# The first unit's expert chosen from half of the tokens, and its first steps put ahead of the last tokens' routing

**Profile.** One profiled execution on the slowest core, in us unless ns is written; L12 is line 12 of the kernel. 1 busy time (PEld: TensorE's weight loads), 2 busy tenths in 40 slices (PEclk: granted clock), 3 DMA queues, 4 the chain that ended last, 5 costly groups with the idle time before them and its releaser, 6 DMA issues.

```text
span 3965.6 us, 65637 instructions; the slowest of 8 cores (3928.2 to 3965.6 us)
## 1 busy us (share of the span) xinstructions
PE 3813.6 (96%) x25456; PEld 2202.9 (56%) x25456; DVE 1542.4 (39%) x2945; ACT 1114.8 (28%) x1486; POOL 537.7 (14%) x599
## 2 busy tenths in 40 slices
PE   6999999989849999999999999999999999999998
PEld 4666666544324444444444444667575767667674
DVE  5555555566621221312212122243434343443434
ACT  4555655642210000000000001233232323333232
POOL 1000000001131111111111121211111111111114
PEclk9999999999979999999999999999999999999999
DMA  7343331177989999999998899998888888888886
GB/s 120 51 69 54 57 52 33 28 166 112 193 166 171 169 166 164 170 163 164 165 154 153 153 175 165 190 164 150 152 151 155 155 150 154 149 141 140 139 144 159
DMA packets 88334, 547.70 MB, mean 138 GB/s; under 512 B 11696, under 2 KB 12096, under 8 KB 33216
## 3 DMA queue, kind: packets, MB, share of 16 engines
q0 software_dynamic: 77648, 506.21, 73.6%
q1 hardware_dynamic: 10384, 37.29, 4.5%
HBM read 954.67 MB, written 52.46 MB: 254 GB/s over the span
## 4 chain that ended last, share of the span: by engine, by line
PE 90%; DMA 5%; DVE 1%; issue 1%; ACT 1%; another core or an unknown queue 1%; DVEq 0%; ACTq 0%; POOL 0%; SPq 0%; POOLq 0%
PE py L1564 22%; PE pg L1533 21%; PE pu L1539 21%; PE pp L845 11%; PE pp L852 5%; PE pu L1525 3%; DMA x_d<-xt 3%; PE pu L1515 2%; DMA ob<-x_tm 1%; PE pp L858 1%; PE py L1551 1%; PE pp L997 1%; PE prk L875 0%; DMA xt<-x_tm 0%
## 5 line engine op out<-in xcount | busy, mean ns | idle before, releaser
L1533 PE MATMUL pg<-xs,wsl 128*128 128x512 bf16 (+2 forms) x4096 | 762.6, 339 | 1.5 <-DVE xs L1385 1.1
L1539 PE MATMUL pu<-xs,wsl 128*128 128x512 bf16 (+2 forms) x4096 | 762.0, 339 | 0.0
L1564 PE MATMUL py<-wsl,hb 128*128 128x512 bf16 x3328 | 727.9, 379 | 6.5 <-DVE yac L1452 3.7
L1189 POOL DMA_INDIRECT wsl<-wall,idxw x384 | 369.7, 963 | 2335.5 <-PE pu L1539 1371.6
L1432 DVE TENSOR_TENSOR hb<-tmp,pu 128x256 bf16<-128x256 bf16 (+1 forms) x320 | 177.5, 555 | 1297.5 <-PE pu L1539 1263.2
L1333 ACT ACTIVATE tmp<-pg 128x256 bf16<-128x256 f32 (+1 forms) x320 | 156.9, 490 | 1594.6 <-PE pg L1533 1499.8
L1539 PEld LDWEIGHTS pu<-xs,wsl 128*128 128x128 bf16 x4096 | 400.8, 98 | 319.4
L1533 PEld LDWEIGHTS pg<-xs,wsl 128*128 128x128 bf16 x4096 | 395.5, 98 | 326.4 <-issue 3.5
L1564 PEld LDWEIGHTS py<-wsl,hb 128*128 128x128 bf16 x3328 | 322.2, 98 | 397.6 <-issue 15.4
L1452 DVE SCALAR_TENSOR_TENSOR yac<-py,tabu,yac 128x512 f32<-128x512 f32 (+1 forms) x476 | 348.5, 735 | 419.1 <-PE py L1564 401.5
L1306 ACT COPY cpw<-wsl 128x4096 bf16 x96 | 346.2, 3607 | 284.5 <-PE py L1564 265.8
(11 more groups left out here) (189 smaller groups left out, 3140.6 us busy)
## 6 DMA issues: line engine op xcount, KB each, us to landing
xt<-x_tm SPq DMA_DIRECT2D x16, 768.0 KB, 16.3
x_d<-xt SPq DMA_DIRECT2D x16, 768.0 KB
xsr_d<-czero POOLq DMA_DIRECT2D x17, 512.0 KB, 13.1
ob<-x_tm POOLq DMA_DIRECT2D x16, 512.0 KB, 37.4
wi<-wip POOLq DMA_DIRECT2D x8, 1024.0 KB, 9.7
wq<-wqh POOLq DMA_DIRECT2D x16, 512.0 KB, 7.5
wf<-wfh POOLq DMA_DIRECT2D x16, 512.0 KB, 5.7
xb<-wod POOLq DMA_DIRECT2D x6, 1024.0 KB, 26.8
```

The lines of the kernel that those rows point to most:

```text
L1189: g.indirect_dma_start(out=w_slot(n % NSLOT), out_offset=None, in_=wall.rearrange("e b p c -> (e b p) c"), in_offset=bass.IndirectOffsetOn ...
L1533: mm = t.matmul(pg[n % 2][:, 0:w * 128], wt[:, k * 128:(k + 1) * 128], xv[:, k, ts], start=(k == 0), stop=(k == NK - 1))
L1539: mm = t.matmul(pu[n % 2][:, 0:w * 128], wt[:, H + k * 128:H + (k + 1) * 128], xv[:, k, ts], start=(k == 0), stop=(k == NK - 1))
L1564: mm = t.matmul(py[y % 4][:], hb[:, h0:h0 + 128], wt[:, c * 512:(c + 1) * 512], start=(c == 0), stop=(c == FC - 1))
```

**Old kernel.**

- time, median of 3 runs: 3974.03 us (3939.07 to 4030.84)
- the profiled execution's own time: 3967.18 us
- its span, slowest core (2): 3965.6 us
- spans of the eight cores: 3928.2 to 3965.6 us
- granted TensorE clock, mean by core: 0.987 to 0.990 of full speed
- PE busy: 3813.6 us (96%)
- DVE, ACT, POOL busy: 39%, 28%, 14%
- chain that ended last: PE 90%, DMA 5%, all else 5%
- moved by DMA: 547.70 MB, mean 138 GB/s
- one load of x, one store of x1 in the output product: 768 KB each
- one scatter or gather of 128 rows: 128 x 2048 bf16, 512 KB
- one weight slot: 128 x 4096 bf16, 1 MB

**Reference program.**

```python
x = x + _L0_attn_ref(_layernorm(x), Wq, Wf, Wi, Wo, g_weight)      # x: (8, 2048, 2048)
x = x + _L0_ffn_ref(_layernorm(x), gate_w, w_gate, w_up, w_down)
...
# attention: gated linear recurrence over 16 heads of 128
q = q * sigmoid(q); g = log_sigmoid(f); k = 1.0 - exp(g)
h = h * exp(g_t)[..., None] + k_t v_t; o_t = q_t h
res = _rms_norm(o, g_weight) @ Wo
...
# feed-forward: two experts, one per token
logits = x @ gate_w.T
probs = softmax(logits); sel = argmax(probs); top_w = probs[sel]
h = silu(x @ w_gate[e].T) * (x @ w_up[e].T)                        # FF = 8192
y = h @ w_down[e].T
out = y[expert of the token] * top_w
```

**Change tried.**

- The expert of tile 0 is chosen when the first 1024 tokens are ranked: expert 0 if at least 512 of them went there, otherwise expert 1. Either way tile 0's four units lie wholly in rows that these tokens have filled. The table now has a row for each such choice and count, and one row of it is gathered from DRAM instead of being selected by VectorE over 33 columns.
- Tile 0's rows are gathered after the tenth token tile's scatter and turned between the output products of token tiles 11 to 14, into the buffer that held x's columns (`xsa`). Three of its weight blocks are gathered behind the scatters of token tiles 12 to 14, three more after the last output product.
- In the first chunk the eight steps of tile 0 come ahead of the eight of tile 1. The last token tile's rank is worked out after the first product of step 1, tile 1's rows are turned behind steps 5 and 6.
- The first 512 columns of x1 are stored in four transfers of 1 MB ahead of the loop, not in sixteen of 256 KB in it. Buffers are placed anew so that the weight slots lie over `ob`.

The core of the diff (declarations, placement of buffers and the upload of the tables are cut):

```diff
-            xb = [Ep(nc.sbuf_tensor(f"xb{s}", [128, NK * 512], BF16)) for s in range(NSL)]
-            ob = [Ep(nc.sbuf_tensor(f"ob{s}", [128, NH * 512], BF16)) for s in range(NSL)]
+            xb = [xsa[:]] + [Ep(nc.sbuf_tensor(f"xb{s}", [128, NK * 512], BF16))[:] for s in range(1, NSL)]
+            ob = [Ep(nc.sbuf_tensor("ob0", [128, NH * 512], BF16))[:]]
...
+            tpa = pst[:].bitcast(BF16)
+            xs_a = xb[0][:].rearrange("p (k t) -> p k t", k=NK)
+            rows_a = [ob[0][:, (1 + j % 3) * H:(2 + j % 3) * H] for j in range(TILES[0])]
+            slot_a = [wsl[:, i * 2 * H:(i + 1) * 2 * H] for i in range(NSLOT)]
...
                                     in_=wod[db][:, hf * 4096:(hf + 1) * 4096]).then_inc(s_wo[db], 16)
+                def first_rows(j):
+                    g.indirect_dma_start(
+                        out=rows_a[j], out_offset=None, in_=xsr_d,
+                        in_offset=bass.IndirectOffsetOnAxis(ap=idxa[:, j:j + 1], axis=0)
+                    ).then_inc(s_xg[j], 16)
+
+                def first_weights(n):
+                    g.indirect_dma_start(
+                        out=slot_a[n], out_offset=None,
+                        in_=wall.rearrange("e b p c -> (e b p) c"),
+                        in_offset=bass.IndirectOffsetOnAxis(ap=idxa[:, TILES[0]:TILES[0] + 1], axis=0),
+                        element_offset=n * 128 * 2 * H).then_inc(s_ws[n], 16)
+
                 g.wait_ge(s_c2, 16 * (3 + PD // 128))
                 for i in range(CH):
                     g.wait_ge(s_pos, i + 1)
                     g.indirect_dma_start(
                         out=xsr_d, out_offset=bass.IndirectOffsetOnAxis(ap=posi[:, i:i + 1], axis=0),
                         in_=xlt[i % NXL], in_offset=None).then_inc(s_xlst[i % NXL], 16)
+                    if i == 9:
+                        g.wait_ge(s_ia, 1)
+                        for j in range(NXL):
+                            g.wait_ge(s_xlst[j], 32)
+                        for j in range(3):
+                            first_rows(j)
+                    if i == 12:
+                        g.wait_ge(s_tp, 2)
+                        first_rows(3)
+                    if i >= 12 and i < 15:
+                        first_weights(i - 12)
+                    if i == 14:
+                        g.wait_ge(s_wm, 3 * CH)
+                        for n in range(3, NSLOT):
+                            first_weights(n)
+                g.wait_ge(s_pt, 1)
+                g.indirect_dma_start(
...
+                def store_xa(s):
+                    src = xa0[:, 2048 * s:2048 * (s + 1)] if s < 2 else xa1[:, 2048 * (s - 2):2048 * (s - 1)]
+                    sy.wait_ge(s_wa, 4 * (s + 1))
+                    sy.dma_start(out=x1_d[2048 * s:2048 * (s + 1), :].rearrange(
+                        "(t p c) d -> p t c d", p=128, c=4)[:, :, 0, :],
+                        in_=src.rearrange("p (t d) -> p t d", t=4)).then_inc(s_xas[s], 16)
+
+                store_xa(0)
                 sy.wait_ge(s_gz, 1)
                 load_x(1)
                 load_x(2)
+                store_xa(1)
                 sy.wait_ge(s_pj, n_front + CH)
                 load_x(3)
                 load_x(4)
+                store_xa(2)
+                store_xa(3)
                 for i in range(CH):
                     sy.wait_ge(s_xl, i + 1)
                     x1v = x1_d[512 * i:512 * (i + 1), :].rearrange("(p c) d -> p c d", c=4)
-                    sy.dma_start(out=x1v[:, 0, :], in_=x1a(i)).then_inc(s_xst[i % NXT], 16)
                     sy.dma_start(out=x1v[:, 1:4, :], in_=xt[i % NXT][:].rearrange("p (c d) -> p c d", c=3)
                                  ).then_inc(s_xst[i % NXT], 16)
                     if i >= 1 and i - 1 + NXT < CH:
                         sy.wait_ge(s_nd, i)
-                        sy.wait_ge(s_xst[(i - 1) % NXT], 32 * ((i - 1) // NXT + 1))
+                        sy.wait_ge(s_xst[(i - 1) % NXT], 16 * ((i - 1) // NXT + 1))
...
+                    if i == 10:
+                        s_.wait_ge(s_xas[0], 16)
+                        s_.wait_ge(s_xas[1], 16)
+                    if 10 <= i < 10 + TILES[0]:
+                        j = i - 10
+                        for hf in range(2):
+                            s_.wait_ge(s_tp, 2 * j + hf + 1)
+                            s_.copy(xs_a[:, hf * 8:(hf + 1) * 8, j * 128:(j + 1) * 128],
+                                    tpa.rearrange("p (k t) -> p k t", k=8)).then_inc(s_xfa, 1)
 
...
+                            v.wait_ge(s_rk, i)
+                            v.tensor_single_scalar(expa[:], prk[:, CH + 1:CH + 2], 128.0 * TILES[0], ALU.is_lt)
+                            v.drain()
+                            v.scalar_tensor_tensor(idxa[:], crts[:, 53:58], expa[:, 0:1], crts[:, 48:53],
+                                                   ALU.mult, ALU.add).then_inc(s_ia, 1)
                         rank_to_row(i - 1)
                 weight_of(CH - 1)
                 rank_to_row(CH - 1)
-                v.wait_ge(s_rk, CH + 1)
                 v.tensor_copy(n0t[:], prk[:, CH:CH + 1])
                 v.drain()
                 v.tensor_scalar(thr[:], crts[:, 16:16 + NP0 - 1], n0t[:, 0:1], None, ALU.is_lt)
                 v.drain()
                 v.tensor_reduce(p0t[:], thr[:], mybir.AxisListType.X, ALU.add)
                 v.drain()
...
+                v.scalar_tensor_tensor(rowt[:], expa[:], float(NP0), p0t[:],
+                                       ALU.mult, ALU.add).then_inc(s_pt, 1)
 
             @program(nc.tensor)
...
                         t.wait_ge(s_pos, i)
+                    if i == CH // 2:
+                        t.matmul(prk[:, CH + 1:CH + 2], onesb[:], cntb[:, i:i + 1],
+                                 start=True, stop=True)
...
                     mm.then_inc(s_rk, 1)
 
+                def first_turn(j, hf):
+                    if hf == 0:
+                        t.wait_ge(s_xg[j], 16)
+                    if 2 * j + hf >= 1:
+                        t.wait_ge(s_xfa, 2 * j + hf)
+                    for k in range(8):
+                        kk = hf * 8 + k
+                        mm = t.transpose(tpa[:, k * 128:(k + 1) * 128],
+                                         rows_a[j][:, kk * 128:(kk + 1) * 128], identb[:])
+                    mm.then_inc(s_tp, 1)
+
+                t.wait_ge(s_pr, 5)
                 t.wait_ge(s_C, NJ)
                 t.wait_ge(s_OE, NJ)
...
                                           wo_k(db, k), start=(k == 0), stop=(k == NK - 1))
                         mm.then_inc(s_wm, 1)
+                        if 11 <= i < 11 + TILES[0] and db != 2:
+                            first_turn(i - 11, 0 if db == 1 else 1)
                     if i >= 1:
                         rank(i - 1)
-                rank(CH - 1)
-                t.wait_ge(s_pos, CH)
-                t.matmul(prk[:, CH:CH + 1], onesb[:], cntb[:, CH:CH + 1],
-                         start=True, stop=True).then_inc(s_rk, 1)
...
 
         gsteps = [gate_steps(gi) for gi in range(len(GROUPS))]
+
+        def steps_of(gi, ch):
+            if gi == 0 and ch == 0:
+                return sorted(gsteps[0], key=lambda st: st[1])
+            return gsteps[gi]
...
+        def turns_behind(n):
+            return {6: (4, 5), 7: (6, 7)}.get(n, ())
+
...
+        def load_of(gi, p, i):
+            return FC * i + p if gi == 0 and p < FC else 2 * (gi * NP + p) + i
+
+        def loaded_at(n):
+            if n < 2 * FC:
+                return 0, n % FC, n // FC
+            gi, r = divmod(n, 2 * NP)
+            return gi, r // 2, r % 2
+
         def slot_of(gi, p, i):
-            return (2 * (gi * NP + p) + i) % NSLOT
+            return load_of(gi, p, i) % NSLOT
 
         def loads_of(gi, p, i):
-            return (2 * (gi * NP + p) + i) // NSLOT + 1
+            return load_of(gi, p, i) // NSLOT + 1
...
 
+                gather_weights(NSLOT)
                 g.wait_ge(s_fin, 1)
                 for j in range(NXL):
                     g.wait_ge(s_xlst[j], 16 * (CH // NXL))
-                for j in range(n_a):
+                for j in range(TILES[0], n_a):
                     gather_rows(0, j)
+                gather_weights(NSLOT + 1)
                 g.wait_ge(s_tab, 16 * CH)
                 for j in range(NXT):
-                    g.wait_ge(s_xst[j], 32 * len(range(j, CH, NXT)))
-                gather_weights(0)
-                gather_weights(1)
+                    g.wait_ge(s_xst[j], 16 * len(range(j, CH, NXT)))
+                for j in range(4):
+                    g.wait_ge(s_xas[j], 16)
                 for u in range(n_a):
                     table_rows(u)
-                g.wait_ge(s_tp, 2 * n_a)
-                for n in range(2, NSLOT):
-                    gather_weights(n)
-                nb = NSLOT
+                nb = NSLOT + 2
                 n_all = 2 * NP * len(GROUPS)
...
                     return cpw[i - 1][:]
 
```

(136 more changed lines are left out.)

69 lines of the change are left out of this document (24 added, 45 removed).

**Forecast.** It took TensorE to bound the kernel nearly everywhere, but not between the output product and the first unit's steps. At most 55 us saved, less 15 us of weight waits, gives 40 us (1%): from 3974 to 3932 us, range 3893 to 3968.

**Effect.** Slower: a run takes 0.87% more time than it did.

The change made the kernel slower: 1.0087 times the time before, 95% interval 1.0059 to 1.0115, from 17 executions of each. The profiled execution took 3987.41 us, against 3967.18 us.

The account below looks back on a forecast made before the run.

Parts of the forecast that it names:

- What bounds the stage: Between the last output product and the first gate product, 65.4 us hold only a scatter, gathers, turns and copies, not TensorE products.
- Their rows are gathered and turned inside the output product, so TensorE should go on at about 1103 us: Behind the output product, the eight leading steps start at about 1103 us instead of 1158; at most 55 us leave the path.
- 15 us of waits for weights as all that comes back: In the leading steps, 40 us of transfers are mostly covered by DMA idle time and early stores; 15 us of waits remain.
- Up to 20 us from storing the first columns of x1 ahead of the loop: In the output product's stage, storing the first columns' 4 MB early covers up to 20 us of the 40 us of transfers.
- The way to a slower kernel: Weights pulled forward delay last x loads and stores, GpSimd's queue holds later blocks; TensorE waits 55 us plus some 15, about 3990.

**Why the prediction was wrong.**

It forecast 3932 us, 1% less (3974 less its 40 us is 3934). Measured was 0.87% more. The main cause is that TensorE waited 47.8 us, in the mean over the cores, at the transposes ("turns") that were moved into the output product, for gathers of rows that had not landed. The last product ended 38.9 us later and the steps behind it took 41.6 us more, against the 58.5 us of gap that went.

**What bounds the stage: right.** Between the last output product and the first step TensorE had only turns and ranks to do for 65.4 us on the slowest core. The change removed this gap; in the mean over the cores 58.5 us went to nothing.

**"Their rows are gathered and turned inside the output product, so TensorE should go on at about 1103 us": this step failed, and it is the main cause.** The turns were counted as free because their data are known early. But TensorE works in program order, and the turn of the first rows stands at token tile 11, while GpSimd issues the gather that feeds it behind the scatter of token tile 9, when TensorE is two tiles ahead of the scatters. On core 6 TensorE was there at 1029.25 us, the gather was issued at 1036.54 us, and the rows had landed at 1060.19 us. On the eight cores TensorE was there 6 to 15 us before the issue, and the transfer took 22 to 26 us more. It waited 28 to 38 us for this gather, and 14 to 19 us more for the fourth, which needs a freed buffer and is issued behind token tile 12: 47.8 us in the mean. VectorE, the stores, the scatters and the routing wait behind TensorE, and DMA falls from 1.04 to 0.53 of its time on core 2 between 1050 and 1100 us. The last output product therefore ended 38.9 us later. With the turns three tiles later, and a buffer for the fourth gather, the same bytes moved in the same stage (224 GB/s on core 2 in those 50 us, 112 GB/s with the change), no turn waited for a gather, the last product ended 17 us sooner than before the change, and the kernel took 3938 to 3961 us, against 3939 to 3982 us before on the same chips: a ratio of 0.997, without an interval. The first down product came 24.3 us sooner than before in one profile and 17.0 us sooner in another, although 23 us of the old gap were back, for turns of two units and the wait for the first weights stood in it. With only a buffer of its own for the fourth gather, and the turns where the change has them, about 34 us of wait were left and the ratio was 1.0042. The Trainium skill, PSUM — Partial Sum Buffer, section Engine vs sequencer instructions, says that matmuls start and complete in program order; the trace agrees, since the two further products of token tile 11, whose data were there, ran only after the 31.07 us wait on core 6.

**15 us of waits for weights as all that comes back: the term was right, and other terms were left out.** The leading steps (the 16 gate and up steps of the first chunk) took 153.2 us for 110.5 us of products, 42.7 us more than the products need and 41.6 us more than before. Of these 42.7 us 14.1 us were waits for weights, as estimated. 13.3 us were a wait for VectorE, which the sum did not have: VectorE takes the gathered table row behind step 0, and that gather, 24 numbers for each partition, took 28.65 us from issue to landing on core 6, with weight blocks ahead of it in the same queue. The wait moved from a lookup in SBUF, 2 us of VectorE's work, to a DMA. This is the lookup in the kernel before, core 2:

```profile
1108.37 0.98 DVE L791 TENSOR_TENSOR ctabs<-ctabs,oneh 128x792 f32<-128x792 f32 x1
1109.43 0.98 DVE L793 TENSOR_REDUCE utab<-ctabs 128x24 f32<-128x792 f32 x1
```

Turning tile 1's four units, 5.9 us of TensorE on core 6, had moved from the gap into the steps and was not counted either. The rest, some 9 us, is "issue" (3.6 us in the mean) and lower clock behind each wait. Of these terms only the table row was tried by itself: with VectorE taking it four steps later the leading steps were 6.6 us shorter, of 13.3 us.

This is the chain of waits in that stretch, core 6 of the kernel with the change (start us, us, what):

```profile
1132.55 22.26 DMA wsl<-wall,idxa
...
1156.17 3.86 PE pg L1641 x13
...
1162.98 0.97 POOL xsr_d L408
...
1164.25 28.65 DMA utab<-ctab,rowt
...
1193.80 0.70 DVE hb L1528
...
1194.63 5.72 PE pu L1649 x16
```

It shows a second link that was missed: the rank of the last token tile stands behind the first product of step 1, so it waits 14 us for the second weight block, which GpSimd issued at 1132.55 us behind the scatter of token tile 13, and the last scatter and the table row start that much later. This link was read, not tried alone. The Trainium skill, DMA: Bandwidth & Descriptors, section Issuing engines are not separate DMA queues, says that DMAs of all issuing engines run on the same 16 DMA engines and interleave; the trace agrees: from 1036 to 1061 us on core 6, while the first row gathers were under way, SyncE's queue took 66.4% and GpSimd's 35.4% of the time of the 16 engines. Ahead of the 12 KB gather of 28.65 us GpSimd had issued four blocks of 1 MB since 1143.69 us; that they are what it waited for was not tried.

**Up to 20 us from storing the first columns of x1 ahead of the loop: too large.** VectorE reached token tile 10 9.3 us sooner with the change, and with the stores put back in the loop still 6.4 us sooner (2 to 3 us of both it had from token tile 0 on), so about 3 us are the store's, and the first down product came at the same time with and without it (1278.8 and 1278.4 us).

**The way to a slower kernel** was named too, at 3990 us: the weights pulled forward delay the loads and stores of x, and all else behind them. The profiled execution took 3987.41 us, but that is chance, for the way was another. Up to token tile 10 VectorE was 9.3 us ahead of the kernel before, so the loads of x were no later there than before; the stores came late only because the work ahead of them did. With the turns three tiles later the stage ran faster than before with all the bytes in it.

**What to carry to other kernels.**

An operation moved ahead on an in-order engine costs nothing only if its data have landed when that engine gets there. Compare the place of the consumer in its own engine's order with the time at which the producer is issued plus its time in the queue, not with the time at which the data are known: TensorE ran two tiles ahead of the engine that issued the gather, and the gather, at a DMA share of 1.02, took 24 us. When DMA share falls in a stage where it was full, look for an engine that stopped everyone behind it, before blaming the bytes.

**What the runs showed of the hardware.**

The waits cost more than their own length. The clock granted to TensorE on core 6 with the change, ahead of and in three restarts:

```profile
1145.00:1155.00 10.00, 0.06 (x1) 0.09 (x2) 0.00 (x0) 0.00 (x0) 2.84 (x3) 0.50 1.05 138
1155.00:1160.00 5.00, 4.78 (x19) 1.98 (x21) 0.00 (x0) 0.00 (x0) 0.00 (x0) 0.70 0.99 60
...
1167.00:1173.00 6.00, 5.23 (x17) 2.12 (x18) 0.00 (x0) 0.00 (x0) 0.00 (x0) 0.72 1.04 175
...
1194.00:1201.00 7.00, 6.37 (x19) 2.52 (x21) 1.62 (x3) 0.60 (x1) 4.71 (x5) 0.65 0.96 245
1201.00:1210.00 9.00, 8.95 (x43) 4.11 (x42) 0.15 (x1) 0.60 (x1) 6.86 (x8) 1.00 1.03 217
```

In the 10 us of the first row TensorE waited for a weight block and the granted clock was 0.50, the lower of its two levels (1.2 GHz). The 16 matmuls behind the wait of 14.7 us for VectorE took 5.72 us (from 1194.63 us), where 16 of them take 3.62 us at full clock; with them this wait cost 17 us.

Between 1213 and 1222 us, on the same core, TensorE's matmuls came one at a time with gaps of 0.3 to 1.1 us, put down to "issue", that is to nothing the profile shows. The gaps fell together with gathers of small packets (320 of 569 under 512 B from 1208 to 1224 us) and were longest, 14.0 and 16.6 us in sum on one core, in the two kernels that take the table row later. In each trace that has such gaps they stand almost only on the four cores of the die with the longer spans. What causes them stays open; no run isolated it.
